# Splitting the inverse root of eight layer norms in two: tiles 0 to 5 ahead of the layer's end, tiles 6 and 7 beside the next norms

### Which function is being tuned?

```python
def _layernorm(x, axis=-1, eps=1e-05):
    m = jnp.mean(x, axis=axis, keepdims=True)
    v = jnp.var(x, axis=axis, keepdims=True)
    return (x - m) / jnp.sqrt(v + eps)
# each of the eight layers, for its function f and its gate g:
# x = x + tanh(g) * f(_layernorm(x), ...)
# xattn 0: small multi-head attention      ffn 0: int8-quantised SwiGLU
# xattn 1: grouped-query attention, 4 groups   ffn 1: low-rank experts, top 2
# xattn 2: channel attention without weights   ffn 2: low-rank experts, thresholded
# xattn 3: grouped-query attention, 8 groups   ffn 3: block-quantised MLP
```

### Which lines change?

The eight variances of a layer norm are taken in two parts. Tiles 0 to 5 are aggregated on VectorE right behind the `bn_stats` of tile 5, while the layer's last two tiles are still to be added, and GpSimd takes their inverse roots ahead of the barrier. Tiles 6 and 7 are aggregated on VectorE behind the `bn_stats` of tile 7, ahead of the barrier; GpSimd takes their inverse roots behind it. VectorE starts the next layer's first norms with the first part and waits for the second part after one to three norms. Three loops that added tiles are written out in part, since the code at tile 5 and 7 now differs.

```diff
+        EARLY = 6
+        norm_no = {"DVE": 0}
+
+        def dve_variances(dve, first, last):
+            dve.drain()
+            for b in range(first, last):
+                dve.bn_aggr(mv[:, b, :], st[:, b, :])
+            dve.drain()
+            dve.tensor_scalar(veps[:, first:last], mv[:, first:last, 1], EPS, None, ALU.add).then_inc(s_var, 1)
 
         def dve_moments(dve, b):
             dve.drain()
             dve.bn_stats(st[:, ds(b, 1), :].rearrange("p a n -> p (a n)"), Xb(b))
+            if isinstance(b, int) and b == EARLY - 1:
+                dve_variances(dve, 0, EARLY)
+            if isinstance(b, int) and b == B - 1:
+                dve_variances(dve, EARLY, B)
 
         def dve_stats(dve, scale=None):
             norm_no["DVE"] += 1
-            dve.drain()
-            for b in range(B):
-                dve.bn_aggr(mv[:, b, :], st[:, b, :])
-            dve.drain()
-            dve.tensor_scalar(veps[:, :], mv[:, :, 1], EPS, None, ALU.add).then_inc(s_var, 1)
-            dve.wait_ge(s_rstd, norm_no["DVE"])
+            dve.wait_ge(s_rstd, 2 * norm_no["DVE"] - 1)
             if scale is not None:
-                dve.tensor_scalar(rstd2[:, :], rstd[:, :], scale, None, ALU.mult)
+                dve.tensor_scalar(rstd2[:, 0:EARLY], rstd[:, 0:EARLY], scale, None, ALU.mult)
                 dve.drain()
 
+        def dve_stats_rest(dve, scale=None):
+            dve.wait_ge(s_rstd, 2 * norm_no["DVE"])
+            if scale is not None:
+                dve.tensor_scalar(rstd2[:, EARLY:B], rstd[:, EARLY:B], scale, None, ALU.mult)
+                dve.drain()
 
-        def pool_rstd(pool):
-            norm_no["POOL"] += 1
-            pool.wait_ge(s_var, norm_no["POOL"])
-            pool.tensor_tensor(rstd[:, :], veps[:, :], nhalf[:, :], ALU.pow).then_inc(s_rstd, 1)
+        def pool_rstd(pool, layer, part):
+            first, last = ((0, EARLY), (EARLY, B))[part]
+            pool.wait_ge(s_var, 2 * layer + part + 1)
+            pool.tensor_tensor(rstd[:, first:last], veps[:, first:last], nhalf[:, first:last], ALU.pow).then_inc(s_rstd, 1)
...
# dve_x0, its end
-            pairs(dve, 0, B, add)
+            pairs(dve, 0, EARLY - 2, add)
+            for b in range(EARLY - 2, B):
+                add(b, b % 2)
...
# dve_f0; likewise behind the first norms of x0 (one), x1 and x3 (two), f1 and f2 (three)
             scales(0, 0)
             scales(1, 1)
             normed(2, 0)
+            dve_stats_rest(dve)
             steady(0, 0, first=True)
...
# dve_x2
             batch(0, 0, first=True)
-            pairs(dve, 1, B - 1, batch)
+            dve_stats_rest(dve, float(P) ** -0.5)
+            pairs(dve, 1, EARLY - 1, batch)
+            batch(B - 3, 1)
+            batch(B - 2, 0)
             batch(B - 1, 1, last=True)
...
# gpsimd; every layer's own pool_rstd call is gone
-            for layer in (pool_x0, pool_f0, pool_x1, pool_f1, pool_rstd, pool_f2, pool_x3, pool_pw, pool_f3):
+            pool_rstd(pool, 0, 0)
+            pool_rstd(pool, 0, 1)
+            for no, layer in enumerate((pool_x0, pool_f0, pool_x1, pool_f1, pool_x2, pool_f2, pool_x3, pool_pw, pool_f3)):
                 layer(pool)
+                if layer not in (pool_pw, pool_f3):
+                    pool_rstd(pool, no + 1, 0)
                 barrier(pool, "POOL")
+                if layer not in (pool_pw, pool_f3):
+                    pool_rstd(pool, no + 1, 1)
```

More of the change, by code:

```diff
@@ L166, in barrier @@
             e.wait_ge(s_bar, 4 * layer_no[who])
-        norm_no = {"DVE": 0, "POOL": 0}
+        EARLY = 6
[6 more added lines that the diff above has]
+            dve.tensor_scalar(veps[:, first:last], mv[:, first:last, 1], EPS, None, ALU.add).then_inc(s_var, 1)
         def dve_moments(dve, b):
@@ L325, in pool_x0 @@
         def pool_x0(pool):
-            pool_rstd(pool)
             def values(n, u, first):
@@ L1403, in pe_x2, with pool_x2 @@
             product(B - 1, 1)
+        def pool_x2(pool):
+            pass
         def act_x2(act):
```

### Where does the old version spend its time?

How to read it: one execution, slowest core, us unless ns; L and a number is a source line. 1 busy time by engine, 2 the same in 40 slices (tenths; PEclk the granted TensorE clock), 3 DMA queues, 4 the chain that set the end, 5 groups by cost and what they waited for, 6 DMA issues and landing times.

```text
span 2189.8 us, 24333 instructions
## 1 busy us (share of the span) xinstructions
PE 1845.2 (84%) x7976; PEld 1251.0 (57%) x7976; DVE 1288.0 (59%) x2170; ACT 573.8 (26%) x1774; POOL 379.2 (17%) x300
## 2 busy tenths in 40 slices
PE   5999676999999998778789999899898954999577
PEld 2555353666767675335567677677676734555233
DVE  5899765363636374774563553644636565554785
ACT  1555363131313121222131231322313212111000
POOL 1444231210101000001421303213112132000000
PEclk9899786999999999899799999999999977999788
DMA  4000200001010101120011111111111032000000
GB/s 184 0 0 0 73 2 0 22 1 36 0 36 0 59 13 39 48 82 1 13 45 58 45 38 35 54 53 40 42 61 45 10 93 65 0 0 0 5 15 19
DMA packets 26113, 73.07 MB, mean 33 GB/s; under 512 B 3400, under 2 KB 8840, under 8 KB 22872
## 3 DMA queue, kind: packets, MB, share of 16 engines
q1 hardware_dynamic: 21432, 58.49, 7.8%
q0 software_dynamic: 4640, 14.09, 2.3%
HBM read 64.84 MB, written 7.73 MB: 33 GB/s over the span
## 4 chain that ended last, share of the span: by engine, by line
PE 59%; DVE 20%; issue 6%; DVEq 5%; ACT 3%; ACTq 3%; DMA 2%; POOL 2%; SPq 0%; POOLq 0%
PE bank L71 29%; PE bank L1803 7%; PE bank L893 4%; PE bank L836 4%; PE bank L1189 3%; DVE slab L1084 2%; PE bank L871 2%; DVE small L424 2%; ACTq L956 2%; PE bank L1383 2%; DVE small L1076 1%; PE bank L1374 1%; DVEq L431 1%; PE bank L1834 1%; DVE slab L1107 1%
## 5 line engine op out<-in xcount | busy, mean ns | idle before, releaser
L71 PE MATMUL bank<-x_part,x_part 128*128 128x512 f32 (+2 forms) x2176 | 619.6, 405 | 10.2 <-DVE X L1125 10.1
L71 PEld LDWEIGHTS bank<-x_part,x_part 128*128 128x128 f32 (+2 forms) x2176 | 401.7, 188 | 121.5 <-DVE X L1125 22.7
L986 POOL TENSOR_TENSOR x_part<-slab,x_part 128x2048 fp32r<-128x2048 f32 (+5 forms) x50 | 158.2, 3182 | 407.3 <-ACTq L923 406.5
L953 ACT ACTIVATE slab<-bank,small 128x128 f32<-128x128 f32 (+1 forms) x384 | 149.3, 401 | 187.3 <-DVE small L1076 186.1
L71 PE MATMUL bank<-x_part_-4096_65,x_part 128*128 128x512 f32 x512 | 165.7, 402 | 9.1 <-DVE slab L1055 7.4
L893 PE MATMUL bank<-slab 128*96 128x512 f32 (+1 forms) x256 | 129.7, 608 | 48.1 <-DVE slab L1107 48.1
L1803 PE MATMUL bank<-slab 128*128 128x512 f32 (+1 forms) x384 | 151.0, 550 | 0.7 <-ACT slab L1742 0.7
L836 PEld LDWEIGHTS bank<-slab 96*128 96x128 f32 (+1 forms) x1024 | 127.6, 193 | 25.4 <-issue 24.2
L1076 DVE TENSOR_REDUCE small<-bank 128x4 f32<-128x512 f32 (+1 forms) x96 | 83.1, 866 | 96.6 <-PE bank L836 96.5
L836 PE MATMUL bank<-slab 96*128 96x128 f32 (+1 forms) x1024 | 130.9, 276 | 0.0
L71 PE MATMUL bank<-x_part_-4096_49,x_part 128*96 128x512 f32 x384 | 124.6, 399 | 1.7 <-DVE x_part L1031 1.7
(11 more groups left out here) (240 smaller groups left out, 2798.8 us busy)
## 6 DMA issues: line engine op xcount, KB each, us to landing
slab<-in_wq SPq DMA_DIRECT2D x8, 1024.0 KB, 4.8
slab<-in_wo SPq DMA_DIRECT2D x8, 1024.0 KB, 4.8
slab<-in_ctx SPq DMA_DIRECT2D x16, 256.0 KB, 2.7
slab<-in_ctxT SPq DMA_DIRECT2D x2, 2048.0 KB, 7.6
quantised_gate_up<-slab SPq DMA_DIRECT2D x16, 256.0 KB
slab<-in_wq SPq DMA_DIRECT2D x4, 768.0 KB, 4.3
slab<-in_wo SPq DMA_DIRECT2D x4, 768.0 KB, 5.6
X<-in_x SPq DMA_DIRECT2D x2, 1024.0 KB, 6.7
```

The source lines that it names most:

```text
L71: mm = pe.matmul(to, l, r, start=first and i == 0, stop=last and i == 2)
L953: act.activation(Eb[b % 2][:, at:at + nk], bank[:, 2 * (b % 2) + at // 512, at % 512:at % 512 + nk], ACT.Exp, bias=nm[b % 2][:, h:h + 1], ...
L986: pool.tensor_tensor(low_[0:n], w[0:n], high[0:n].bitcast(F32), ALU.subtract)
```

### How long did it take before?

| what | value |
|---|---|
| median of 3 runs | 2192.56 us (2185.75 to 2193.37) |
| profiled execution: its time, its span | 2191.6 us, 2189.8 us |
| mean granted clock of TensorE | 0.927 |
| PE busy | 1845.2 us (84%) |
| DVE busy | 1288.0 us (59%) |
| ACT busy | 573.8 us (26%) |
| POOL busy | 379.2 us (17%) |
| chain that ended last | PE 59%, DVE 20%, issue 6%, DVEq 5%, POOL 2% |
| `bn_aggr`, line 180 | 64 of them, 147 / 149 / 184 ns (lowest, median, highest) |
| `veps`, line 182 | 8 of them, 171 / 172 / 172 ns |
| `pow`, line 191 | 8 of them, 1635 / 1638 / 1682 ns |

### What did the forecast say?

Bound at seven borders by a serial chain of aggregates, epsilon and pow that nothing overlaps; gains of 7.4 us less 2.8 for early blocks leave 4.6, so 2188 us, with 2180 to 2196 for 8 in 10.

### Did it help?

Change in run time: -0.66%.

| | before | after |
|---|---|---|
| median | 2191.95 us (4 runs, 2185.75 to 2193.37) | 2174.65 us (4 runs, 2170.96 to 2176.04) |
| ratio, 95% interval | | 0.9934 [0.9913, 0.9955] |
| span of the profiled execution | 2189.8 us | 2174.2 us |
| mean granted clock of TensorE | 0.927 | 0.932 |
| PE, DVE, ACT, POOL busy | 1845.2, 1288.0, 573.8, 379.2 us | 1841.8, 1286.7, 573.5, 382.0 us |

The kernel became 0.66% faster, by 0.45 to 0.87%.

A forecast was written before the change was run, and what follows sets the result against it.

The forecast's parts named there:

- each border's chain gets 2.1 us shorter: At all seven layer borders: six aggregates and the pow leave the serial chain, some 2.1 us each, 15 us over seven.
- f1 and f2 gain 2.0 each: At the starts of f1 and f2: TensorE waits for the first norm alone, so each gains 2.0 us.
- x1 gains 2.0 and x3 0.3: x1: two norms precede GpSimd's weight splitting, the third falls into it, 2.0 us; x3: splitting hangs on the barrier, 0.3.
- f0 gains 1.0: At the start of f0: GpSimd must finish the second pow (1.64 us) before scaling the first tile, gain about 1.0 us.
- x2 starts 0.5 later: At x2: the context load releasing TensorE is issued behind the barrier, which comes 0.55 us later, a loss of 0.5.
- the early blocks cost 0.9 each in x0, f0 and x2: At tile 5, where VectorE paces the layer's end: six aggregates, epsilon and two drains, about 0.9 us each, 2.8 together.
- the last stage gains 0.6: At the last layer's weights (pw): the gathers start 0.6 us earlier, counted as gain.
- the pow beside the norms might hold them up: Strongest way to end slower: at each border the pow delays the norms 1.6 us, gain gone, 2199 us.

### Why was the forecast a third of the gain?

**Main cause of the outcome.** At the border between two layers VectorE and TensorE stood still while eight variances were aggregated and GpSimd took their inverse roots. The change takes most of that off the path at all seven borders: from the end of the last `bn_stats` to the first norm it was 2.89 to 2.91 us at five of them, 3.14 at x2 and 3.30 at the weights of the last layer, and is 0.78 to 0.79, 1.02 and 1.92. At its start x1 gains 3.0 us, f0 1.8 and x3 1.4; by the means of their stages f1 and f2 gain 3.2 each (ten stages unsplit, four split) and the last stage 0.8. The early aggregates cost 0.8 each where VectorE sets the pace (x0, f0 and x2), x2 loses 0.4 at its start, and loops written out give 0.6 back. That leaves some 11 us, beside 14.5 by the timed ratio (0.9934 of 2192, 10 to 19 by its interval). Against the 4.6 us of the forecast f1 and f2 give 2.4 more together, x3 1.1, x1 1.0, f0 0.8, the loops 0.6 and the rest 0.7. With only x1 and x3 split the ratio was 0.9956, with only f1 and f2 0.9952, with only f0, x2 and the last layer's weights 0.9971, and with the loops written out and nothing split 0.9983 [0.9963, 1.0002]. What f1, f2 and x1 gain above the chain's 2.1 us comes from two further waits that the shorter border avoids: TensorE's lowered clock in f1 and f2, and part of VectorE's collision with GpSimd in x1.

**That each border's chain gets 2.1 us shorter: right at six of seven.** 2.9 us became 0.78 at five and 3.14 became 1.02 at x2; at the last layer's weights it was 1.4 us (3.30 to 1.92). The prediction began from this and from 15 us over seven borders, and then argued two thirds of it away.

**That f1 and f2 gain 2.0 each: too small, and the step that failed was a term left out.** The prediction priced TensorE's wait and not what the wait does to the matmuls behind it. Unsplit, TensorE had been idle for 5.1 to 5.5 us and then ran its first twelve transposes in 2.71 to 2.79 us; split, it had been idle for 3.0 and ran them in 1.50 to 2.46. The granted clock over the 5.1 us from the first transposes of f2 was 0.58 before and 1.00 after. With the border unsplit and 2.84 us of added matmuls to fill TensorE's wait, the granted clock was 1.00, the transposes took 1.57 us and the stages 52.7 and 52.8 us and not 54.6: 1.8 to 1.9 us for the clock alone, with the chain as long as before. At 1.00 in both, the split made 52.8 into 50.7, the chain's 2.1. The split took the whole of this at two of four borders (50.6 and 50.7 us) and little at the other two (52.2), which is how 2.1 became 3.2. What decides which of the two a border gets, the runs don't show. The Trainium skill, "TensorE: Matmul & The Clock Gate", section on the HAM clock gate, says that the throttled state is the default and that activity releases it; the traces agree so far that behind 5.1 us without work the granted clock was 0.58, with 27 matmuls in 5.1 us, and 1.00, with 43, where added matmuls had filled the wait.

**That x1 gains 2.0 and x3 0.3, as the third norm falls into the splitting: the mechanism was right, both sizes were too small.** The norms did move ahead of GpSimd's splitting of the weights, and the third fell into it, as forecast. But before, two norms together took 4.76 us in x1 and 5.19 in x3, and now 1.00, with the third norm at 2.10 and 3.18 in place of 0.54 and 0.89. The forecast for x3 took the third norm to end about as late as before, because the splitting hangs on the barrier. The splitting did begin 0.6 us later against the last `bn_stats` (3.70 us behind it and not 3.11), but the third norm ended 8.5 us behind it and not 9.5, and the first product came 19.34 us behind it and not 20.75: 1.4 us. In x1 the third norm ended 6.8 us behind it and not 9.8, and the first product came 17.35 us behind it and not 20.33: 3.0 us. With only these two borders split, the stages were 461.3 and 738.1 us, where the kernel before had 464.0 and 741.2; in x3 the clock takes part in that, as the stage was 738.2 and 738.3 in two kernels without a split there. The Trainium skill, "Advanced Engine Details and Errata", section on VectorE performance modes, says that VectorE's second SBUF port is shared with GpSimd, so that GpSimd's instructions and VectorE's two-port ones block each other. The trace agrees so far that a norm of 0.54 us took up to 4.73 beside GpSimd's 128x2048 subtraction, while VectorE's subtraction of two tensors at its side, with one operand in PSUM, kept its 0.69. It does not agree for the small pow: two norms that began 0.07 us behind a pow of 128x2, which took 0.69 us, kept their 0.54 to 0.55, and the measurement decides.

**That f0 gains 1.0, since GpSimd must finish a second pow of 1.64 us: the term was mis-sized.** A pow of two columns took 0.69 to 0.90 us, not 1.64, and ended as the first normed tile became ready. TensorE's first work came 1.76 us earlier.

**That x2 starts 0.5 later: right.** TensorE waits there for a load that is issued behind the barrier; its first matmul came 4.36 us behind the last `bn_stats` where it was 3.95 before, though the norm was ready 2.1 us earlier. With x2, f0 and the last layer's weights alone split it was 4.58; unsplit it was 3.79 to 3.95 in six profiles and 4.36 in a seventh.

**That the early blocks cost 0.9 each in x0, f0 and x2: right in size, and partly paid back.** From the `bn_stats` of tile 5 to the next add in x0 it was 1.43 us with the block and 0.61 without, 0.82 more, and the same in f0 and x2. The prediction left out that the loops were written out beside it: a tile of x0 takes 2.26 us and not 2.42, 0.6 over four.

**That the last stage gains 0.6, since its gathers start 0.6 earlier: near in size, by luck.** The first gather started 1.59 us behind the last `bn_stats` and not 3.10, so 1.5 earlier, as the pow took 0.71 us there and not 1.68. The stage was 406.2 and 406.6 us split, and 406.9 to 407.5 in six of seven profiles unsplit, 0.8 by the means of these, so about half of it did not reach the end.

**That the pow beside the norms might hold them up: no.** Two norms beside it took 1.00 us, three 1.46, as before.

**What stays open.** The stages x0 (249 to 253 us), f0 (91 to 97) and x2 (101 to 107) move by 4 to 6 us from profile to profile with the granted clock, in x2 also with the very same code (102.7 and 106.8). Whether an early block makes the clock fall there more often can't be read from two or three profiles. The 11 us located fall 3 short of the 14.5 timed, which the interval allows. Nor is it settled whether writing out the loops gives 3.7 us or nothing; with nothing split it came with a fall of the clock late in x1 (0.57 over 4 us, where the kernel before had 1.00), worth some 1.6 us, and why is open.

### What carries over to other kernels?

A serial stretch that nothing overlaps is worth its length at every place where it stands, and more where TensorE's clock falls behind it: price the matmuls behind it at both levels of the clock. Look at which engine's bulk work starts as the stretch ends, for work that now gets done ahead of it saves the collision as well. Before a difference between two profiles is put down to a change, profile the old kernel twice, compare stage by stage, and compare stages at the same granted clock: here single stages moved by 4 to 6 us with no change at all.

### What did the runs show of the hardware that was not expected?

- GpSimd's pow on 128 partitions took 1.64 us for 8 columns, 1.32 for 6 and 0.69 to 0.90 for 2, so most of it grows with the columns.
- An idle time of TensorE of 5.1 to 5.5 us was followed by twelve transposes at the lower clock each time (2.71 to 2.79 us, ten of ten); one of 3.0 us by 1.50, 1.50, 1.93 and 2.46; one of 1.6 us, 2.8 us of matmuls and 0.6 us more by 1.57.
- Written out, a VectorE loop body of three instructions took 2.26 us, and 2.42 as a loop.
- The same idle time of TensorE, 2.26 us at the same place late in x1, was followed by a granted clock of 0.57 over 4 us in a kernel with nothing split, and of 1.00 in the kernel before: 19 and 29 matmuls.
